# Four stages of a graph network joined by waits for stores, and seven updates fetched ahead

### Which function is being tuned?

```python
def _L3_gnn_ref(x, edge_index, W_msg, b_msg, W_att, b_att, W_ih, b_ih, W_hh, b_hh, gamma, beta):
    ...
    xs = x[src]
    xd = x[dst]
    att = jax.nn.sigmoid(xs @ W_att[:d] + xd @ W_att[d:] + b_att)
    messages = (xs @ W_msg + b_msg) * att
    aggregated = jax.ops.segment_sum(messages, dst, num_segments=num_nodes)
    gi = aggregated @ W_ih.T + b_ih
    gh = x @ W_hh.T + b_hh
    ...
    h_new = (1.0 - z) * n + z * x
    mean = jnp.mean(h_new, axis=0)
    var = jnp.var(h_new, axis=0)
    return gamma * (h_new - mean) * jax.lax.rsqrt(var + BN_EPS) + beta
...
h = jnp.maximum(_layernorm(x, axis=-1), 0.0)
x = x + _L0_gnn_ref(h, edge_index, edge_type_8, ...)
h = jnp.maximum(_layernorm(x, axis=-1), 0.0)
x = x + _L1_gnn_ref(h, edge_index, edge_type_16, ...)
h = jnp.maximum(_layernorm(x, axis=-1), 0.0)
x = x + _L2_gnn_ref(h, edge_index, edge_attr_9, ...)
h = jnp.maximum(_layernorm(x, axis=-1), 0.0)
x = x + _L3_gnn_ref(h, edge_index, ...)
```

### What was edited?

The blocks of the first three layers become one block, and those of the gated layer and of the last stage another. The barrier between the third and the fourth layer stays; at the other three joints each engine waits, before it goes on, until the stores of the layer before have landed (`settled`). GpSimd makes its first four copies of gather indices ahead of that wait, once the layer before has read its gathered rows (`edges_read`), and SyncE loads weights ahead of it, once the products are done (`products_done`). The gated layer fetches seven steps for the last stage, not three: three in its third step from the end, as before, then three in the next and one in the last. The slots at the end of the list stand in another order. Each kind of layer allocates only the semaphores that it uses.

```diff
+            def sp_program(sp):
+                if last is not None:
+                    last.settled(sp)
...
+                def load(g, a, lap):
+                    if first(lap) and a < held + len(fetched):
+                        return
+                    if not first(lap):
+
+                        sp.wait_ge(stored[a], lap * 16)
+                    sp.dma_start(updT[a], newT[:, bass.ds(step_of(g) * step_w, step_w)]).then_inc(loaded[a], 16)
+                    sp.dma_start(full[a], of_step(x3, step_of(g)).rearrange(
+                        "(p j) d -> p j d" if by_partition else "(j p) d -> p j d", p=P)).then_inc(loaded[a], 16)
+                laps(sp, load)
...
+            def act_program(act):
+                if last is not None:
+                    last.settled(act)
+                act.wait_ge(v_s, 2)
+                act.activation(std[:, 0:1], std[:, 0:1], ACT.Sqrt).then_inc(sd_s, 1)
...
+            if last is not None:
+                return Layer(sp_program, pool_program, act_program, dve_program, pe_program, None, None, None)
...
-            for here in (0, step_w + rows_w, 2 * (step_w + rows_w), spare_at - gx_w, GX_AT):
+            for here in (GX_AT, spare_at - gx_w, 2 * (step_w + rows_w), step_w + rows_w, 0):
                 places.append((spare(here, step_w), by_tile(spare(here + step_w, rows_w))))
-            fetched = [own.enter_context(nc.semaphore(f"fetched{a}")) for a in range(3)]
+            fetched = [own.enter_context(nc.semaphore(f"fetched{a}")) for a in range(7)]
...
+                def edges_read(eng):
+
+                    wait_apart(eng, s["eh"], ITERS * J)
+
+                def products_done(eng):
+
+                    wait_apart(eng, s["ndone"], ITERS * 2)
+
+                def settled(eng):
+
+                    for a in range(BUFS):
+                        wait_apart(eng, st[a], 16 * len(range(a, ITERS, BUFS)))
+                    if kind == 0:
+                        wait_apart(eng, pick_s, 4 * N_TYPE16 + 1)
+                    if kind == 1:
+                        wait_apart(eng, s["next_w"], 11)
+                        wait_apart(eng, s["next_mix"], sum(len(terms) for terms in pairs.values()))
+
                 def pool_program(pool):
...
+                    if last is not None:
+                        last.edges_read(pool)
                     for e in range(gathered, BUFS):
                         copy_index(number(e))
+                    if last is not None:
+                        last.settled(pool)
                     for e in range(gathered, GATHERED):
...
+                    if last is not None:
+                        last.products_done(sp)
                     for dst_ap, src_ap in weights:
                         sp.dma_start(dst_ap, src_ap).then_inc(s["w"], 16)
                     if node_weight is not None:
                         sp.dma_start(node_w, node_weight).then_inc(s["w"], 16)
+                    if last is not None:
+                        last.settled(sp)
 
...
-                    for a in range(BUFS):
-                        sp.wait_ge(st[a], 16 * len(range(a, ITERS, BUFS)))
+
+                    if kind == 2:
+                        for a in range(BUFS):
+                            sp.wait_ge(st[a], 16 * len(range(a, ITERS, BUFS)))
...
+                    if last is not None:
+                        last.settled(act)
...
-                with nc.Block() as block:
-                    block.sync(sp_program)
-                    block.gpsimd(pool_program)
-                    block.scalar(act_program)
-                    block.vector(dve_program)
-                    block.tensor(pe_program)
-                end_phase()
+                return Layer(sp_program, pool_program, act_program, dve_program, pe_program,
+                             edges_read, products_done, settled)
...
-                        sp.wait_ge(st[i.phase], 16)
+                        sp.wait_ge(st[i.phase], 16 * i.lap + 16)
...
-                            for e in range(len(fetched)):
+                            for e in range(3):
                                 fetch(number(e))
+                        if isinstance(i.value, int) and i.value == LAST - 1:
+
+                            wait_apart(sp, s["eh"], ITERS * 2 * J)
+                            fetch(number(3))
+                            fetch(number(4))
+                            for a in range(BUFS):
+                                wait_apart(sp, ms[a], 16 * len(range(a, ITERS, BUFS)))
+                            fetch(number(5))
+                        if isinstance(i.value, int) and i.value == LAST:
+
+                            wait_apart(sp, s["agg"], 2 * LAST)
+                            fetch(number(6))
                     steps(body)(sp)
+
+                def settled(eng):
+
                     for a in range(BUFS):
-                        sp.wait_ge(st[a], 16 * len(range(a, ITERS - BUFS, BUFS)))
+                        wait_apart(eng, st[a], 16 * len(range(a, ITERS - BUFS, BUFS)))
+                    wait_apart(eng, s["res"], GROUPS)
 
...
+            second_layer = fused("s1", 1, x1, x2, [(w_all[:, 0:R1 * D].rearrange("p (b o) -> p b o", b=R1),
+                                     bases.rearrange("b i o -> i b o"))], self_w, first_layer)
...
+            third_layer = fused("s2", 2, x2, x3, [], None, second_layer)
+
+
+            with nc.Block() as block:
+                @block.sync
+                def _(sp):
+                    first_layer.sync(sp)
+                    second_layer.sync(sp)
+                    third_layer.sync(sp)
+
...
-            last_phase("s4", x3, W, True, places, BUFS, fetched, (gains, gains_ld))
...
+            fourth_layer = gated_layer(x3)
+            normalised = last_phase("s4", x3, W, True, places, BUFS, fetched, (gains, gains_ld), fourth_layer)
+            with nc.Block() as block:
+                @block.sync
+                def _(sp):
+                    fourth_layer.sync(sp)
+                    normalised.sync(sp)
...
+                    normalised.tensor(pe)
+
+            end_phase()
```

More of the change, by code:

```diff
@@ L15 @@
 import math
+from collections import namedtuple
 from contextlib import ExitStack
@@ L186, in number @@
     return Step(n, n % 4, n // 4)
+Layer = namedtuple("Layer", "sync gpsimd scalar vector tensor edges_read products_done settled")
 def build(nc, x, src, dst, dst_next, dst_flat, type8_flat, attr, type16, type8, w_rel, root, bias, self_w, bases, base_w,
@@ L304, in build, with last_phase @@
         bn_st = coef[:, 0:GROUPS * 6].rearrange("p (g c) -> p g c", c=6)
-        def last_phase(name, x3, row_w, by_partition, places=None, held=0, fetched=(), gains=None):
+        def last_phase(name, x3, row_w, by_partition, places=None, held=0, fetched=(), gains=None, last=None):
             step_w = NT * P
@@ new lines, in sp_program @@
+            def sp_program(sp):
+                if last is not None:
+                    last.settled(sp)
+                if gains is None:
+                    sp.dma_start(gb[:, 0:1], gamma).then_inc(f_ld, 16)
+                    sp.dma_start(gb[:, 1:2], beta).then_inc(f_ld, 16)
+                def load(g, a, lap):
[7 more added lines that the diff above has]
+                laps(sp, load)
@@ new lines, in act_program, with scaled @@
+            def act_program(act):
[3 more added lines that the diff above has]
+                act.activation(std[:, 0:1], std[:, 0:1], ACT.Sqrt).then_inc(sd_s, 1)
+                act.wait_ge(v_s, 5)
+                def scaled(g, a, lap):
+                    in_slot(act, a, lap)
+                    act.activation(updT[a], updT[a], ACT.Identity, bias=gb[:, 3:4], scale=gb[:, 2:3]
+                                   ).then_inc(y_s, 1)
+                laps(act, scaled)
@@ new lines, in pe_program, with flip @@
+            def pe_program(pe):
+                if last is not None:
+                    last.settled(pe)
+                def flip(g, a, lap):
+                    pe.wait_ge(y_s, g + 1)
+                    if not first(lap) or a >= 3:
+                        pe.wait_ge(res_s, g if a == 0 and slots % 3 else g - 2)
+                    for k in range(NT):
+                        mm = pe.transpose(banks(a)[:, k // J, k % J * P:(k % J + 1) * P],
+                                          updT[a][:, k * P:(k + 1) * P], ident[:])
+                    mm.then_inc(tr_s, 1)
+                laps(pe, flip)
@@ new lines, in dve_program, with add @@
+            def dve_program(dve):
+                if last is not None:
+                    last.settled(dve)
+                dve.wait_ge(gb_ld, 32)
+                dve.bn_aggr(mv[:, 0, :], coef[:, 0:GROUPS * 6]).then_inc(v_s, 1)
+                dve.wait_ge(v_s, 1)
+                dve.tensor_scalar(std[:, 0:1], mv[:, 0, 1:2], EPS, None, ALU.add).then_inc(v_s, 1)
+                dve.wait_ge(sd_s, 1)
+                dve.reciprocal(rstd[:, 0:1], std[:, 0:1]).then_inc(v_s, 1)
```

(93 more changed lines are left out.)

### Where does the old version spend its time?

One profiled execution on the slowest core, in us unless ns is written; L12 is line 12 of the kernel. 1 busy time (PEld: TensorE's weight loads), 2 busy tenths in 40 slices (PEclk: granted clock), 3 DMA queues, 4 the chain that ended last, 5 costly groups with the idle time before them and its releaser, 6 DMA issues. The chain is left out here.

```text
span 2539.3 us, 58068 instructions
## 1 busy us (share of the span) xinstructions
PE 2123.7 (84%) x13440; PEld 1696.4 (67%) x13440; DVE 2012.8 (79%) x4951; ACT 1758.9 (69%) x4708; POOL 1465.4 (58%) x1927
## 2 busy tenths in 40 slices
PE   2999999999769999848877763999999999998454
PEld 2999999999669999837666652555555555554333
DVE  6899999999857888759999972788888888887332
ACT  1566666666469999857877744888888888886332
POOL 4576767765477666168888846765555555510221
PEclk9999999999989999979999985999999999999655
DMA  3476666666569999847888874555454555542998
GB/s 86 124 200 185 186 186 187 186 185 181 163 190 300 295 299 295 252 141 220 260 257 263 261 233 140 160 157 152 150 151 150 152 154 154 154 134 91 384 409 312
DMA packets 494088, 516.56 MB, mean 203 GB/s; under 512 B 55864, under 2 KB 410688, under 8 KB 493952
## 3 DMA queue, kind: packets, MB, share of 16 engines
q1 hardware_dynamic: 448480, 398.16, 49.7%
q0 software_dynamic: 45472, 116.88, 16.0%
HBM read 335.68 MB, written 179.14 MB: 203 GB/s over the span
## 5 line engine op out<-in xcount | busy, mean ns | idle before, releaser
L946 POOL DMA_INDIRECT wide<-x_w,src_at x392 | 388.1, 990 | 140.0 <-issue 93.7
L860 PE MATMUL psum<-wide,sel 128*128 128x128 f32 x2352 | 412.3, 278 | 18.6 <-DMA wide<-rows_later 9.9
L860 PEld LDWEIGHTS psum<-wide,sel 128*128 128x128 f32 x2352 | 346.6, 196 | 50.4 <-issue 39.7
L859 PE MATMUL psum<-w_all,nhT 128*128 128x128 f32 x1568 | 309.1, 279 | 24.7 <-DMA wide<-rows_later 8.1
L859 PEld LDWEIGHTS psum<-w_all,nhT 128*128 128x128 f32 x1568 | 238.9, 193 | 35.1 <-issue 18.9
L1605 POOL DMA_INDIRECT wide<-x_w,src_at x196 | 204.6, 1044 | 82.4 <-issue 45.7
L830 POOL TENSOR_SCALAR sel<-ids,rel_now 128x128 f32<-128x128 f32 x392 | 232.8, 606 | 20.0 <-POOL rel_now L824 10.1
L1605 POOL DMA_INDIRECT wide<-x_w,dst_at x196 | 199.6, 1018 | 64.5 <-issue 63.9
L946 POOL DMA_INDIRECT wide<-in_x,src_at x180 | 174.7, 970 | 79.9 <-issue 41.9
L910 DVE BATCH_NORM_STATS2 o_st<-wide 128x6 f32<-128x256 f32 x588 | 205.7, 412 | 0.7 <-DVE wide L1304 0.3
L1473 PE MATMUL psum<-w_all,masked 128*128 128x128 f32 x1600 | 186.7, 278 | 12.7 <-DVE masked L1241 10.8
(11 more groups left out here) (186 smaller groups left out, 5648.1 us busy)
## 6 DMA issues: line engine op xcount, KB each, us to landing
wide<-x_w SPq DMA_DIRECT2D x192, 520.0 KB, 20.5
wide<-rows_later SPq DMA_DIRECT2D x1176, 64.0 KB
x_w<-wide SPq DMA_DIRECT2D x98, 520.0 KB
rows_later<-wide SPq DMA_DIRECT2D x147, 256.0 KB
x_w<-wide POOLq DMA_DIRECT2D x49, 520.0 KB
wide<-rows_first SPq DMA_DIRECT2D x392, 64.5 KB
wide<-in_x SPq DMA_DIRECT2D x49, 512.0 KB
out_x<-wide POOLq DMA_DIRECT2D x49, 512.0 KB, 7.3
```

Of the source, the lines that this page charges most:

```text
L859: pe.matmul(o, nhT[:, c, j * P:(j + 1) * P], node_w, start=True, stop=False)
L860: mm = pe.matmul(o, sel[:, c, j, :], win[:, i.phase, c * J + j, 0:D], start=node_w is None and not added, stop=j == J - 1 or not added)
L946: pool.indirect_dma_start(gx_[:, e.phase, k, :], None, x_in, bass.IndirectOffsetOnAxis(src_at[:, a, k:k + 1], 0)).then_inc(ga[a], 16)
```

### How long did it take before?

| | before |
|---|---|
| median of three | 2543.49 us (2540.68 to 2548.18) |
| the profiled execution, its own time / its span | 2543.01 us / 2539.3 us |
| busy share of the span | PE 84%, DVE 79%, ACT 69%, POOL 58% |
| mean granted TensorE clock | 0.925 of full speed |
| HBM traffic | 203 GB/s over the span |
| in forty slices, the last three | 384, 409 and 312 GB/s |
| load of a step's rows / store of a step's output | 520.0 KB / 512.0 KB |

### What was predicted before the run?

The last stage was taken as bound by its transfers at 409 GB/s. Savings of 4.3 (fetches), 1.1 (last joint), 2.1 and 2.1 us (second and first joints) sum to 9.6 us, giving 2534 us, range 2527 to 2541.

### Did it help?

About level: a run takes 0.21% less time than it did.

Twenty runs of each kernel, side by side, gave 2539.01 us for the changed one (2534.83 to 2544.54) and 2544.0 us for the kernel before (2536.91 to 2548.89): a ratio of 0.9979, 95% interval 0.9972 to 0.9987, or about 5 us less (3.3 to 7.1). The forecast was 9.6 us less. The two profiled executions differ by only 2.2 us (spans of 2539.3 before and 2537.1 after): the first layer took 691.7 us before and 693.3 after, and the second and third together 824.1 and 825.9. In the eight profiles of this study the first layer takes 690.8 to 693.3 us and the other two 823.7 to 827.7, without regard to the change, so 3.5 us of what the change gained is hidden by scatter there. So the traces are compared stage by stage.

The account below looks back on a forecast made before the run.

Parts of the forecast that it names:

- 5.4 us were expected: Last stage and the joint before it: 4.3 us net from moved fetches plus 1.1 us from waits replacing the barrier.
- the forecast's own terms for the two joints, 4.2 us: First and second joints: 2.1 us saved at each, by waits and by index copies moved ahead of them.
- the four added fetches are free where they go: End of the gated layer: four added step loads cost nothing, transfer engines being busy 0.32 and loads issued behind last row loads.
- they are worth 10.3 us of transfer, mostly given back: Last stage: moving 4.2 MB out saves 10.3 us at 409 GB/s, of which 4.3 us net remains.
- About 6 us: Start of the last stage: transfers stand still this long, after one slot's load, until the first store.
- the gain of the waits at the last joint adds to it (1.1 us): Joint before the last stage: VectorE's 1.26 us idle falls to perhaps 0.2 us of waits, saving 1.1 us.
- The first joint, 2.1 us forecast: First joint: the same 2.1 us saving assumed as at the second joint.
- the second, 2.1 forecast: Second joint: 1.1 us plus 1.0 us saved, as GpSimd's index copies move ahead of the wait.
- which stays: Second joint: most of the 5.8 us from GpSimd's last store issue through the barrier is the store's landing, not saved.

### Why was the prediction right in direction and twice too large?

**The outcome and its main cause.** The change takes about 5 us off (ratio 0.9979, interval 0.9972 to 0.9987). A joint is the place where one layer ends and the next begins. By stretches of the two traces: 0.95 us at the first joint (5.28 to 4.33, from the layer's last statistics to the next layer's first gather), 3.0 at the second (7.92 to 4.91), 2.0 from the last statistics of the fourth layer to the end (192.9 to 190.9, the "last stretch"), less 0.6 lost at the third joint (5.09 to 5.67): 5.4 us. More than half of the gain is thus the waits that replace the first two barriers; with all the waits but without the four added fetches the kernel took 0.9987 (0.9977 to 0.9996) of the time before. The forecast was 9.6 us, and most of the miss is in the last stage, where 5.4 us were expected and 2.0 came. The time, 2539.0 us, lies in the forecast range (2527 to 2541), but 0.60 of the chances stood on a gain of over 0.3%, and 0.21% came, which had 0.35. It was also helped by luck: the forecast's own terms for the two joints, 4.2 us, gave 1.7, and 2.3 us at the second joint came from a drain that it did not have.

**That the four added fetches are free where they go: right.** They double the transfers at the end of the fourth, gated layer (share 0.32 to 0.60 over 40 us), and the layer's length stayed (812.3 and 812.1 us), with TensorE busy all of those 40 us.

**That they are worth 10.3 us of transfer, mostly given back: right, and with barriers also in size.** The last stretch's transfers are busy 170.2 us, not 180.6. Given back is the time between the only load that is left to the start of the stage and the first store, in which the transfers stand still. "About 6 us" was forecast for it (9.2 us to the first store less 2.6 us of loading is 6.6, so 3.7 net by its own terms, not 4.3). With the fetches alone and every barrier kept, the transfers stood still 6.0 us longer than before, the last stretch fell from 192.9 to 188.0 us (3.2 us by what was left to move after 40 us), and the kernel gained 0.16% (0.05 to 0.27). With the whole change they stood still 8.4 us longer.

**That the gain of the waits at the last joint adds to it (1.1 us): this step failed.** Two things were missing in it. First, the waits are not 0.2 us but 0.6: VectorE passes five of them, one every 0.12 us, and was idle 0.65 us where the barrier took 1.26. Second, and larger: without the barrier's block end GpSimd does not drain after its gathers. In the kernel before that drain stood 17.1 us long, from 2228.9 us, in the shadow of the other engines. With it left out, a stall stood between the first and the second store of the last stage: 3.65 us from one to the other in all four kernels that have waits at that joint and no drain, 1.68 to 1.69 in the four that have the barrier or a drain. One drain ahead of the waits removed the stall (1.68 us) and moved 0.6 MB more in the first 40 us, 1.5 us at the stage's rate. The stall hurts because nothing is there to fill it: with seven steps fetched one slot is left to load, and every later load waits for a store. In the 4 us around the stall the transfers moved 119 GB/s, and 246 with the drain; with three steps fetched they moved 378, stall and all. With the barrier put back at the last joint alone, the last stretch was 188.1 us, not 190.9, and the kernel took 0.9958 (0.9944 to 0.9972) of the time before, against 0.9979 (0.9972 to 0.9987) for the whole change. So with seven steps fetched the waits at that joint cost more than the barrier that they replaced: by some 1 us in what was left to move after 40 us (55.2 and 54.8 MB), and by up to 2.8 us in the stretch, of which 1.3 us lie behind the last store and are not explained. With three steps fetched they did not: 191.4 us against 192.9 with the barrier.

The drain in the kernel before, by the view of its line (duration in ns, start in us):

```profile
L1963 POOLq DRAIN  x1: 17067/17067/17067, 2228.9 to 2228.9; - x1
```

The waits that VectorE passes after the change, in the chain that ended last (start, us, what):

```profile
2345.67 0.52 DVE coef L1927
2346.22 0.05 DVEq L225
2346.27 0.10 issue
2346.39 0.10 issue
2346.51 0.10 issue
2346.62 0.09 issue
2346.74 0.09 issue
2346.82 2.82 DVE mv L402
```

**The first joint, 2.1 us forecast, 0.95 measured; the second, 2.1 forecast, 3.0 measured.** The same two things, waits and a drain, with the other sign for the drain at the second. Six to seven waits follow each other on GpSimd ahead of its first gather, about 0.1 us each, which the forecast took for nothing. At the second joint the barrier had been waiting for GpSimd's drain: it took 5.23 us and ended 5.80 us after the layer's last statistics, while SyncE had passed its waits for the same stores at 3.52. The forecast took that whole time for the landing of the store ("which stays"); 2.3 us of it were the drain, and went. At the first joint the drain had ended before the last statistics (it ran from 680.7 to 691.4 us, they ended at 691.7), so nothing came of it there. The view of that block end's line at the second joint, before:

```profile
L1557 POOLq DRAIN  x1: 5232/5232/5232, 1085.0 to 1085.0; - x1
L1557 SPq COMPARE_BRANCH  x1: 38/38/38, 1087.9 to 1087.9; - x1
```

The drain runs from 1085.0 to 1090.2 us; SyncE leaves its waits for the stores at 1087.9.

One drain that lay in the path was removed and paid 2.3 us, another that lay in the shade was removed and cost about 1.5, by the bytes moved in the last stage's first 40 us.

**What the forecast did not have: the barrier that stays got dearer.** The third joint grew by 0.6 us. The clearing of the semaphores at that barrier now covers those of three layers: its longest instance is 0.79 us, from 0.36, and the drain ahead of it 0.26, from 0.14. The two views of that line, before and after:

```profile
L206 POOLq DRAIN  x7: 78/133/154, 7.8 to 2533.4; - x7
L206 POOLq EVENT_SEMAPHORE_RANGE_CLEAR  x7: 51/291/356, 7.9 to 2533.5; - x7
```

```profile
L210 POOLq DRAIN  x4: 78/134/263, 7.8 to 2530.4; - x4
L210 POOLq EVENT_SEMAPHORE_RANGE_CLEAR  x4: 51/287/787, 7.9 to 2530.6; - x4
```

(Durations are in ns, shortest, median and longest, then the first and the last start in us.)

**What stays open.** What GpSimd does in the 2 us of the stall is not shown, only that a drain at an earlier time removes it. With the drain the last stretch was 190.4 us and with the barrier 188.1, though both had moved the same by 40 us (11.3 and 11.1 MB); about 1.3 us of the difference lies behind the last store, where it took 12.0 us in two kernels with merged code, and 11.1 to 11.3 in three others with the same merged code, so merging alone does not make it. The rest of it is not explained. The two kernels' ratios, 0.9963 and 0.9958, do not tell them apart.

### What carries over to other kernels?

Before a barrier is replaced by waits, look in the trace for what else stood at it, above all drains: one that ends last is part of the barrier's price, and one that ended long before does work that has to be done somewhere, so keep it, in the idle time. When loads are moved out of a stage that is bound by transfers, count the time until the first store can free a slot: transfers moved ahead pay only in part once the queue runs dry before that store (5.0 us of 10.3 here). Then what stands ahead of the first stores (statistics, waits, a stall of the issuing engine) counts: a first store 3.8 us earlier took 4.9 us off the last stretch with seven steps fetched. It took 3.25 us off with three, although the transfer engines were busy throughout, so a busy queue alone is no proof that an earlier store is worth nothing.

### What did the runs show of the hardware?

- GpSimd's drain behind DMAs of its own outlasts their landing: 5.23 us at the second joint, ending 2.3 us after SyncE's waits for the same stores had passed; 17.1 us when it was queued behind the last gathers. Without a drain, a stall of about 2 us stood between the next two DMAs that it issued, at the same place in four traces.
- A store's row in the timeline ends long before its data is there: the first store of the last stage is 0.96 us long, and the wait for its slot ended 3.1 us after the row's end (2357.0 and 2360.1). The Trainium skill says the same on its page "Perfetto Trace Analysis", section "DMA Instruction — SWDGE (GPSIMD)": the end shown for such an instruction is that of descriptor generation, not of the movement of data. The trace agrees as far as the 3.1 us show that the row's end is not that of the movement.
- Stores alone moved 311 and 372 GB/s in two stretches of 4 us, loads alone 413 and 417 in two of 8 us, and the mix 399 to 409, each at a share of 1.02 to 1.03. The Trainium skill, page "DMA: Bandwidth & Descriptors", section "Bandwidth", puts the ceiling of the ports at 435 GB/s; the highest of these stretches, loads alone, is 417. Why stores alone are slower was not tried.
- A wait followed by a count costs 0.12 us on VectorE and 0.10 us on GpSimd, also where it has long been fulfilled. Five in a row are 0.6 us.
